# A graph network: GpSimd's gathers in engine loops, and gathered rows through two alternating tiles kept by a plain transfer

### Which function is being tuned?

```python
x = _layernorm(x + attention_1(x, src, dst, edge_attr_3, ...))
x = _layernorm(x + mean_batch_norm(x, W_l, W_r, b, gamma, beta, edge_index))

# second attention: e has one number per edge
e = leaky_relu(concatenate([x[src], x[dst]], axis=-1) @ W.T + b)
alpha = segment_softmax(e, dst)
x = _layernorm(x + segment_sum(x[src] * alpha, dst, n))

# three graph convolutions with self loops, then a softmax over the channels
x = _layernorm(x + _L3_gnn_ref(x, edge_index, W1, b1, W2, b2, W3, b3))
```

### What was edited?

The gathers of the mean stage, both GCN stages and the output stage, and the scatters of the output stage, are written as loops on GpSimd. A loop can't name a column of the index table by a fixed address, so each iteration first copies its 8 columns to one of two small tiles (`cols`, `ways`), and the indirect transfers read their indices there. In the dense stage the rows of the second attention no longer go straight to `k.rows`: they land and are gathered in one of two tiles `R`, a plain transfer of SyncE copies the tile to its place in `k.rows`, and the dot product multiplies in place in `R` after that copy. Before, 25 landings were issued at the start of the stage; now two are, and each later one waits for the dot product that frees its tile.

```diff
-def gather_rows(nc, pool, k, table, slot, landed, got, bound, q):
...
+def stage_columns(nc, cols, w, columns, staged, q):
+    nc.gpsimd.tensor_copy(cols[w][:, :], columns[:, bass.ds(2 * CT * q, 2 * CT)]).then_inc(staged, 1)
+
+def gather_rows(nc, pool, cols, passed, table, slot, landed, got, bound, q, w, b):
+    pool.wait_ge(landed[w][b], ring_count(q, w, 16))
+    pool.sem_inc(passed, 1)
+    for t in range(CT):
+        c = b * CT + t
+        nc.gpsimd.indirect_dma_start(out=slot(w, b, t), out_offset=None, in_=table,
+                                     in_offset=bass.IndirectOffsetOnAxis(ap=cols[w][:, c:c + 1], axis=0),
+                                     bounds_check=bound, oob_is_err=False).then_inc(got[w][b], 16)
+
+def gather_loop(nc, pool, k, cols, staged, passed, table, slot, landed, got, bound):
+    def step(q, w, more=True):
+        pool.wait_ge(staged, q + 1)
+        gather_rows(nc, pool, cols, passed, table, slot, landed, got, bound, q, w, 0)
+        if more:
+            if not isinstance(q, int) or q >= 1:
+                for b in range(2):
+                    pool.wait_ge(got[1 - w][b], ring_count(q - 1, 1 - w, 16 * CT))
+            stage_columns(nc, cols, 1 - w, k.pos, staged, q + 1)
+        gather_rows(nc, pool, cols, passed, table, slot, landed, got, bound, q, w, 1)
+
+    stage_columns(nc, cols, 0, k.pos, staged, 0)
+    step(0, 0)
+    with pool.Fori(0, ITERS // 2 - 1) as j:
+        step(2 * j + 1, 1)
+        step(2 * j + 2, 0)
+    step(ITERS - 2, 1)
+    step(ITERS - 1, 0, more=False)
...
 def mean_stage(nc, k):
-                for q in range(ITERS):
-                    gather_rows(nc, pool, k, k.d1, ..., landed, got, bound, q)
+                gather_loop(nc, pool, k, cols, staged, passed, k.d1, ..., landed, got, bound)
...
 def output_stage(nc, k, out):
+                def gather(q, w):
+                    if not isinstance(q, int) or q >= 2:
+                        for b in range(2):
+                            pool.wait_ge(got[w][b], ring_count(q - 2, w, 16 * CT))
+                    stage_columns(nc, cols, w, k.pos, staged, q)
+                    pool.wait_ge(staged, q + 1)
+                    for b in range(2):
+                        gather_rows(nc, pool, cols, passed, k.d5, slot, landed, got, in_tables, q, w, b)
+
+                def scatter(q, w):
+                    if not isinstance(q, int) or q >= 2:
+                        for b in range(2):
+                            pool.wait_ge(scattered[w][b], ring_count(q - 2, w, 16 * CT))
+                    stage_columns(nc, ways, w, k.put, sent, q)
+                    pool.wait_ge(sent, q + 1)
                     for b in range(2):
                         pool.wait_ge(e["norm"], last_of(q, b))
+                        pool.sem_inc(passed, 1)
...
+                with pool.Fori(0, ITERS // 2 - 1) as j:
+                    gather(2 * j + 2, 0)
+                    scatter(2 * j, 0)
+                    gather(2 * j + 3, 1)
+                    scatter(2 * j + 1, 1)
...
 def dense_stage(nc, k, out):
+                def gather(q, w):
+                    if not isinstance(q, int) or q >= 2:
+                        pool.wait_ge(got[w], ring_count(q - 2, w, 16 * G))
+                    stage_columns(nc, cols, w, k.pos, staged, q)
+                    pool.wait_ge(staged, q + 1)
+                    pool.wait_ge(landed[w], ring_count(q, w, 16))
+                    pool.sem_inc(passed, 1)
                     for t in range(G):
-                        c = q * G + t
                         nc.gpsimd.indirect_dma_start(
-                            out=k.rows[:, c * C:c * C + C], out_offset=None, in_=k.d2,
-                            in_offset=bass.IndirectOffsetOnAxis(ap=k.pos[:, c:c + 1], axis=0),
-                            bounds_check=bound, oob_is_err=False).then_inc(got[q % 2], 16)
+                            out=R[w][:, t * C:t * C + C], out_offset=None, in_=k.d2,
+                            in_offset=bass.IndirectOffsetOnAxis(ap=cols[w][:, t:t + 1], axis=0),
+                            bounds_check=bound, oob_is_err=False).then_inc(got[w], 16)
...
             @block.sync
             def _(sp):
-                def land(n):
-                    for q in range(PIECE * n, PIECE * n + PIECE):
-                        sp.dma_start(groups(k.rows[:, q * G * C:(q + 1) * G * C], G), one(by_pair(k.s2), q))\
-                            .then_inc(landed[n], 16)
+                def land(q, w):
+                    if not isinstance(q, int) or q >= 2:
+                        sp.wait_ge(dotted, q - 1)
+                    sp.dma_start(groups(R[w][:, :], G), one(by_pair(k.s2), q)).then_inc(landed[w], 16)
+
+                def keep(q, w):
+                    sp.wait_ge(got[w], ring_count(q, w, 16 * G))
+                    sp.dma_start(k.rows[:, bass.ds(q * (G * C), G * C)], R[w][:, :]).then_inc(kept[w], 16)
...
                 for i in range(4):
                     load(i, i % 2)
-                    land(i)
-                land(4)
-                with sp.Fori(0, pairs // 2 - 2) as j:
+                    if i < 2:
+                        land(i, i)
+                with sp.Fori(0, half) as j:
                     load(2 * j + 4, 0)
                     store(2 * j)
+                    keep(2 * j, 0)
+                    land(2 * j + 2, 0)
                     load(2 * j + 5, 1)
                     store(2 * j + 1)
+                    keep(2 * j + 1, 1)
+                    land(2 * j + 3, 1)
+                load(2 * half + 4, 0)
+                store(2 * half)
+                keep(ITERS - 3, 0)
+                land(ITERS - 1, 0)
+                keep(ITERS - 2, 1)
+                keep(ITERS - 1, 0)
+                load(2 * half + 5, 1)
+                store(2 * half + 1)
...
                 def dots(q, w):
-                    dve.wait_ge(got[w], ring_count(q, w, 16 * G))
-                    if not isinstance(q, int) or q >= 2:
-                        dve.wait_ge(dotted, q - 1)
-                    v.tensor_tensor(groups(W[w][:, :], G), groups(k.rows[:, bass.ds(q * (G * C), G * C)], G),
+                    dve.wait_ge(kept[w], ring_count(q, w, 16))
+                    v.tensor_tensor(groups(R[w][:, :], G), groups(R[w][:, :], G),
                                     k.w_att_s[:, :].unsqueeze(1).to_broadcast([P, G, C]), ALU.mult)\
                         .then_inc(weighed, 1)
                     dve.wait_ge(weighed, q + 1)
-                    v.tensor_reduce(out=k.dot[:, bass.ds(q * G, G)], in_=groups(W[w][:, :], G), op=ALU.add, axis=AX)\
+                    v.tensor_reduce(out=k.dot[:, bass.ds(q * G, G)], in_=groups(R[w][:, :], G), op=ALU.add, axis=AX)\
                         .then_inc(dotted, 1)
```

More of the change, by code:

```diff
@@ L1188, in again @@
     return not isinstance(q, int) or q >= 2
-def gather_rows(nc, pool, k, table, slot, landed, got, bound, q):
[L1193 to L1198, removed]
-                                         in_offset=bass.IndirectOffsetOnAxis(ap=k.pos[:, c:c + 1], axis=0),
-                                         bounds_check=bound, oob_is_err=False).then_inc(got[w][b], 16)
+def stage_columns(nc, cols, w, columns, staged, q):
[25 more added lines that the diff above has]
+    step(ITERS - 1, 0, more=False)
 def dense_rows(ap, c):
@@ L1542, in mean_stage @@
                                        for n in ("landed", "got", "d1_in", "agg_out"))
+        cols = pairs("cols", [P, 2 * CT], I32); staged = g.sem("staged"); passed = g.sem("passed")
         e = {n: g.sem(n) for n in ("starts", "turned", "summed", "back", "mean", "masked", "gram")}
@@ L1548, in _ @@
                 bound = pool.to_reg(EP - 1)
-                for q in range(ITERS):
-                    gather_rows(nc, pool, k, k.d1, lambda w, b, t: W[w][b][:, t * C:t * C + C], landed, got, bound, q)
+                gather_loop(nc, pool, k, cols, staged, passed, k.d1, lambda w, b, t: W[w][b][:, t * C:t * C + C],
+                            landed, got, bound)
             @block.sync
@@ L2326, in _ @@
                 bound = pool.to_reg(EP - 1)
-                for q in range(ITERS):
-                    gather_rows(nc, pool, k, k.d3, lambda w, b, t: ends(W[w][b])[:, t, 0, :], landed, got, bound, q)
+                gather_loop(nc, pool, k, cols, staged, passed, k.d3, lambda w, b, t: ends(W[w][b])[:, t, 0, :],
+                            landed, got, bound)
             @block.sync
@@ L2473, in _ @@
                 bound = pool.to_reg(EP - 1)
-                for q in range(ITERS):
-                    gather_rows(nc, pool, k, k.d4, lambda w, b, t: W[w][b][:, t * H:t * H + H], landed, got, bound, q)
+                gather_loop(nc, pool, k, cols, staged, passed, k.d4, lambda w, b, t: W[w][b][:, t * H:t * H + H],
+                            landed, got, bound)
             @block.sync
@@ L2622, in output_stage @@
         twice = g.sb("twice", [P, C])
```

(52 more changed lines are left out.)

### Where does the old version spend its time?

How to read it: one execution, slowest core, us unless ns; L and a number is a source line. 1 busy time by engine, 2 the same in 40 slices (tenths; PEclk the granted TensorE clock), 3 DMA queues, 4 the chain that set the end, 5 groups by cost and what they waited for, 6 DMA issues and landing times. The chain is left out here.

```text
span 4194.7 us, 54313 instructions
## 1 busy us (share of the span) xinstructions
PE 2740.6 (65%) x13512; PEld 1924.6 (46%) x13512; DVE 2587.6 (62%) x4778; ACT 1647.0 (39%) x3810; POOL 2220.9 (53%) x2199
## 2 busy tenths in 40 slices
PE   3666941333334676786999999968889888733332
PEld 3666630222222455664555555536667655532222
DVE  5887521888888344665899989966533333343333
ACT  2444231333333001655888888841112233311111
POOL 3777776777875774001773000000077676577777
PEclk9777555666666566887999999977666699955555
DMA  4887111222222333656432232314455555422221
GB/s 117 215 221 213 52 44 37 59 60 64 64 63 44 78 81 69 135 129 147 127 108 95 90 105 96 99 39 92 89 140 146 140 137 139 114 56 52 53 52 32
DMA packets 901942, 408.53 MB, mean 97 GB/s; under 512 B 644319, under 2 KB 824021, under 8 KB 901856
## 3 DMA queue, kind: packets, MB, share of 16 engines
q1 hardware_dynamic: 837868, 379.90, 34.6%
q0 software_dynamic: 64000, 27.78, 3.5%
HBM read 256.36 MB, written 182.59 MB: 105 GB/s over the span
## 5 line engine op out<-in xcount | busy, mean ns | idle before, releaser
L1198 POOL DMA_INDIRECT g_W<-d,pos x400 | 425.4, 1064 | 960.7 <-DMA g_W<-s 845.2
L890 POOL DMA_INDIRECT at_W<-in_x,at_idx x400 | 482.5, 1206 | 128.9 <-issue 127.7
L2844 POOL DMA_INDIRECT rows<-d,pos x200 | 209.2, 1046 | 402.8 <-DMA rows<-s 340.6
L950 PE MATMUL at_pA<-ident,at_W 128*128 128x128 f32 x200 | 55.7, 433 | 450.3 <-DMA at_W<-in_x,at_idx 413.9
L2697 PE MATMUL ou_pA<-ident,ou_W 128*128 128x128 f32 x200 | 55.1, 431 | 347.8 <-DMA ou_W<-d,pos 346.3
L482 POOL DMA_INDIRECT where<-mg_stage_v,mg_stage_i x200 | 238.8, 1194 | 72.5 <-issue 56.1
L1198 POOL DMA_INDIRECT me_W<-d,pos x200 | 207.0, 1035 | 99.5 <-issue 60.6
L1198 POOL DMA_INDIRECT ou_W<-d,pos x200 | 202.5, 1012 | 88.9 <-issue 60.7
L950 PEld LDWEIGHTS at_pA<-ident,at_W 128*128 128x128 f32 x200 | 35.7, 217 | 463.4 <-DMA at_W<-in_x,at_idx 372.8
L497 POOL DMA_INDIRECT mg_stage_v<-where,mg_stage_i x200 | 209.1, 1046 | 71.8 <-issue 55.0
L2758 DVE TENSOR_TENSOR_SCAN ou_T<-same,ou_T,ou_pA 64x512 f32<-64x512 f32 (+1 forms) x50 | 63.6, 1272 | 280.6 <-PE ou_pA L2697 275.1
(11 more groups left out here) (455 smaller groups left out, 8413.1 us busy)
## 6 DMA issues: line engine op xcount, KB each, us to landing
de_X<-x SPq DMA_DIRECT2D x98, 256.0 KB
out<-de_O SPq DMA_DIRECT2D x98, 256.0 KB, 2.2
mg_x<-in_x SPq DMA_DIRECT2D x97, 256.0 KB
x<-mg_z SPq DMA_DIRECT2D x97, 256.0 KB, 4.5
x1T<-mg_zt SPq DMA_DIRECT2D x97, 256.0 KB, 5.9
de_XF<-x1T SPq DMA_DIRECT2D x97, 256.0 KB
at_V<-mlp SPq DMA_DIRECT2D x100, 128.0 KB
s<-g_HS SPq DMA_DIRECT2D x50, 256.0 KB
```

Source lines behind the costliest of these rows:

```text
L890: gp.indirect_dma_start(out=W[w][b][:, (2 * t + h) * C:(2 * t + h + 1) * C], out_offset=None, in_=a["x"], in_offset=bass.IndirectOffsetOnAxis(
L950: i = t.transpose(pA[b][:, n * P:n * P + P], W[w][b][:, n * P:n * P + P], k.ident[:, :])
L1198: nc.gpsimd.indirect_dma_start(out=slot(w, b, t), out_offset=None, in_=table, in_offset=bass.IndirectOffsetOnAxis(ap=k.pos[:, c:c + 1], ax ...
L2844: nc.gpsimd.indirect_dma_start(out=k.rows[:, c * C:c * C + C], out_offset=None, in_=k.d2, in_offset=bass.IndirectOffsetOnAxis(ap=k.pos[:, ...
```

### What were the times without the change?

| | |
|---|---|
| median of 3 runs | 4198.81 us (4172.25 to 4199.82) |
| profiled execution, its own time | 4196.49 us |
| span in the profile | 4194.7 us |
| GpSimd busy in the span | 2220.9 us (53%) |
| VectorE busy in the span | 2587.6 us (62%) |
| TensorE busy in the span | 2740.6 us (65%) |
| chain that ended last, by line | gathers L1198 5%, scatters L2644 5%, issue 3% |
| dense stage, window 2060 to 2160 us | DVE 95.41, PE 97.88, ACT 88.33 us busy; granted clock 0.98 |
| dense stage, window 2460 to 2560 us (no dot products) | DVE 89.64, PE 97.88, ACT 88.92 us busy; granted clock 1.00 |
| output store of the dense stage, issue to landing | 2.2 us median, 256 KB |
| output stage, window 3700 to 4170 us | POOL 360.61 us busy of 470, x359 |

### Faster or slower?

Change in run time: +4.4%.

The changed kernel takes 4386.13 us (median of 10 runs, 4358.29 to 4398.01) against 4195.17 us (median of 10, 4172.25 to 4211.24): a ratio of 1.0445, 95% interval 1.0414 to 1.0477. It is slower by about 191 us. The profiled execution took 4364.57 us with a span of 4362.8 us.

The account below looks back on a forecast made before the run. Bound by VectorE (95% busy) and nearly TensorE (98%) in the dense stage, GpSimd's gathers in the mean, GCN and output stages. Terms 100 + 15 - 15 + 15 + 25 = +140 us gave 4335 us, range 4240 to 4430.

Parts of the forecast that it names:

- the stall: Dense stage: VectorE stands still for SyncE's late copy, about 4 us for each of 25 dot products, +100 us.
- the start of the stage: Dense stage: twenty row loads leave its start, -15 us.
- the copies of the output stage: Output stage: two index-column copies per iteration with a wait behind each, +25 us.
- The copy lands about 4.5 us after the dot product could have started: Dense stage: copy queues behind both output stores and four loads, landing about 4.5 us late; a store takes 2.2 us.
- TensorE's lookahead gives back 0.5 to 1 us: Dense stage: lookahead gives back VectorE's present gaps of 0.5 to 1 us, leaving about 4 us per dot product.
- The last dot product waits for a late gather: End of dense stage: the gather starts late, 8 times 1.3 us and two transfers, +15 us.
- Copies of index columns ahead of use: Three stages, mean and both GCN: one copy per iteration, off a latency, +15 us.
- Loops as such cost nothing that shows: GpSimd loops: count of gathers unchanged, and straight-line code shows the same 0.30 us gap.

Follow-up runs that it names:

- the product apart from the ring: Changed kernel with the dot product reading the ring tile and writing to the next unused group of k.rows, not waiting for the copy: 4258.81 us, ratio 1.0170.

### Why was the prediction right, and where its terms were off?

The forecast was slower, 4335 us between 4240 and 4430, by a stall of VectorE in the dense stage and small costs of index copies. The kernel took 4386.13 us, slower by a ratio of 1.0445, and the main cause is the one named: VectorE's dot product waits for a copy to `k.rows` that SyncE issues behind the output stores, and those wait for VectorE's own last normalization. With the dense stage alone put back, the ratio was 1.0126. With the copy only issued earlier in SyncE's queue, and everything else of the change kept, VectorE's wait for it fell from 100.7 to 16.5 us, the dense stage from 969.8 to 852.3 us and the ratio to 1.0190. The forecast was 51 us low. Three terms were off, the stall, the start of the stage and the copies of the output stage, and all three the same way, so errors that cancel did not bring the time into the range. (Within the stall itself a wait 0.8 us shorter than estimated did offset part of what came behind it.)

Point by point:

- *The copy lands about 4.5 us after the dot product could have started.* Near: the waits are 3.67 us on average, 3.65 and 4.19 us in two steps in the middle of the stage. The reason given for the size was partly wrong: it was to queue behind four loads and two stores, yet VectorE went on 2.3 us after the copy's issue, about what a lone store takes to land (2.2 us median). The wait is the 1.3 us until the issue plus one landing, 2.3 us. The Trainium skill, "SBUF — State Buffer", section "The DMA setup-cost knee", has every transfer pay about 2 us whatever its size, mostly completion. The trace agrees: 2.3 us for these 256 KB, and 2.2 us for a scatter of the output stage (128 rows of 256 bytes, 32 KB). So a shorter copy would have saved little of the wait by this estimate; an earlier copy, or a dot product that does not wait for it, took it away.
- *TensorE's lookahead gives back 0.5 to 1 us, which leaves about 4 us per step.* This step of the reasoning failed. A step grew from 16.35 to 21.70 us on average, so beside the stall of 3.67 us another 1.7 us was lost, not regained. TensorE's lookahead ends where it needs a result of VectorE that comes behind the dot product: it stood still for 105.4 us in 23 such waits, where before it was 2.6 us in one. Behind such a wait of 3.76 us its granted clock was 0.56 for 3.6 us, and two groups of matmuls took 3.77 us, not 2.29; in six other steps they took 3.78 to 4.16 us. That is 1.5 to 1.9 us, enough for the 1.7; no run keeps the stall without the lower clock, so its share is read from these rows and not tested apart. VectorE's other waits in the stage, for ScalarE's and TensorE's results, grew by 34.5 us, and TensorE's granted clock in that half fell from 0.98 to 0.85. Both went back with the stall: with the copy issued first, these waits were 42.4 us (73.5 in the changed kernel, 39.0 before), steps 16.35 us and the clock 0.98. From the first to the last dot product the stage took 362.5 us before and 496.7 us after, 134 us more; without the last one's wait of 12.7 us, the term of 100 us came out at about 120 us.
- *Twenty row landings less at the start: -15 us.* Failed. From the stage's first load to the first output normalization it was 53.5 us before and 55.5 us after, so nothing came back there; what the first steps did wait for was not tested.
- *The last dot product waits for a late gather: +15 us.* Held: 12.7 us after, and 12.8 or 13.4 us where the other waits were gone.
- *Copies of index columns ahead of use, in the mean and both GCN stages: +15 us.* Held: 6 + 9 + 0 us.
- *Two copies with a wait behind each in the output stage: +25 us.* Mis-sized, +47 us. The attention loop showed 1.15 us of gap for four copies together, and I took a part of it for each copy. But a single copy leaves the same gap of 1.15 us as four do there: 0.20 us of copy, 0.95 us of wait. Fifty of them are 42 us more, and four gaps of 1.6 us, whose cause stays open, add 5 us. With both columns copied one iteration ahead the stage took 538.6 us, against 533.8 us before and 581.3 us after, so the wait right behind the copy, and not the loop as such, was the cost. The Trainium skill, "GPSIMD Engine Reference", section "Instruction dispatch", says that consecutive GpSimd instructions are no barrier between its cores, so a wait on the copy is needed before its result is read; here that wait costs 0.95 us when it stands right behind the copy, and next to nothing when four or more indirect transfers stand between (the gap behind the copy is 0.16 or 0.17 us, less than the usual 0.30 us).
- *Loops as such cost nothing that shows.* Held. Gaps in the loops are 0.30 us as in straight-line code, but for those four and one of 1.83 us in the dense stage, whose straight-line code before also had one of 1.90 us. The Trainium skill, "Runtime: NRT & Kernel Launch", section "Instruction fetch mechanics", has a taken branch stall for instruction fetch when its target isn't in the window of loaded code. With the columns copied ahead, the output stage took 4.8 us more than straight-line code over 25 iterations, 50 copies included, so no run here shows such a stall of any weight on GpSimd. Whether the four gaps of the changed kernel are such stalls is not shown.

### What carries over to other kernels?

Where a queue is in order, a transfer that an engine waits for must not stand behind a transfer that waits for that same engine: move it up as soon as its data is there, or take the dependence out. A short stall on a busy engine can cost more than itself when another engine is nearly as full and waits for it in turn: here 3.7 us became 5.4 us per step. A wait of GpSimd for its own small copy cost the same here for one copy as for four, and went away with the copy made one iteration ahead.

### What did the runs show of the hardware that was not expected?

TensorE's granted clock in one and the same stage differs between executions of one kernel. The second attention has identical instructions in all kernels here. In one execution of the changed kernel it ran at a mean of 0.69 (between the levels 1.2 and 2.4 GHz) with TensorE 188.09 us busy of 241.0; in another at 0.89 with 140.77 us busy of 206.9. A pair of matmuls of the same line took 2.07 us in the slower and 1.12 us in the faster execution. All began the stage at 0.50 (1.2 GHz) while TensorE had little to do; the quick ones then went to 1.00 within 60 us and stayed there, the slow one of the changed kernel stayed between 0.67 and 0.74 from 40 us into the stage on. With the product apart from the ring, the clock came to 0.97 only in the last 40 us of the stage, which took 235.5 us. The quick kind was seen in three of the four profiles with the long dense stage (970 us) and in none of the four with one of 828 to 857 us. But seven timed executions of the kernel before took 4172 to 4180 us at a mean granted clock of 0.738 to 0.740, or 4191 to 4205 us at 0.729 to 0.735, which would fit both kinds there too; they have no profile by stage. Whether the dense stage has a hand in it, or chance alone, stays open; it moves a single execution by some 35 us.

The dense stage shows the granted clock fall both with and without a wait ahead of it. In the changed kernel it was 0.56 for the 3.6 us behind a wait of TensorE of 3.76 us. In the kernel before it was 0.64 from 2285.70 to 2290.40 us, with TensorE busy all through that time and the 1.8 us ahead of it, in which the clock was 1.00.
